# A new hand-laid order of steps for a four-block kernel on eight cores

## The chip, the cores and the metric

The kernel runs on the 8 cores of one Trainium2 chip. The batch of 32 samples is split, 4 samples to a core, and every core runs the same program on its own samples. The metric is the device time in microseconds (us) of the slowest core.

## The reference

The input `x` has 32 samples of 96 channels by 32x32 points (1024 tokens). It goes through four blocks, each of the form `x = x + block(gn(x))`, where `gn` is a group norm with 32 groups:

```
x = x + _L0(_gn(x))   # depthwise 3x3 conv, BatchNorm, 1x1 conv -> q (1024 queries), k, v (256 keys); 6 heads of 16; softmax; out
x = x + _L1(_gn(x))   # attention over channels: 96x96 per sample, 8 heads, softmax, out
x = x + _L2(_gn(x))   # Mamba: in_proj 96->384, conv of 3 taps, silu, dt/B/C, scan over 1024 tokens, 192x16 states, gate, out
x = x + _L3(_gn(x))   # clustering: 16 centres per region, cosine, sigmoid, argmax, aggregate and hand back, out
```

The scan of the third block is the bulk of it: `h = exp(dt*A)*h + dt*u*B`, `y = sum over states of h*C`, for 192 channels and 16 states.

## The kernel before

All arithmetic is written once per sample as small steps, and the steps of one sample fall into six **lanes**, each a chain of Python generators, one generator for each engine:

- **F** (first): group norm, the depthwise convolutions and q, k, v of block 0 (`first_pe`, `first_dve`, ...). 21 steps of PE and 15 of DVE a sample.
- **A** (second): the scores' maxima, the exponentials and the output of block 0. 63 steps of PE, 29 of DVE. Its last PE step is `proj`, its last DVE step is `res0` (L705).
- **V** (mid): block 1 and the projections of block 2 up to dt and dt*u (`mid_pe`, `mid_dve`, `mid_act`, `mid_pool`). About 44 steps of PE and 41 of DVE a sample. Its PE part has 12 convolution steps (L859) and 4 more of the same size (L864) in a row; its last PE steps are `dt0` and `dt1` (L883), its last DVE steps the four `log1p` (L1072), behind which POOL makes `dt` and `dtu` (L1100, L1105).
- **C** (scan): 48 tiles a sample of 128 x 512. For each tile PE broadcasts B into PSUM (`b`, L1464, one step), DVE multiplies it by dt*u (`in`, L1489) and scans (`h`, L1497), two steps, ACT makes the decay (L1478), POOL multiplies by C (`hc`, L1515), and SP loads C's rows into `cx`. `b` of tile n waits for `h` of tile n-2; `h` of tile n waits for `hc` of tile n-3.
- **Y** (sums): PE adds up `hc` over the states in the bank `yb` (L1545, 52 steps a sample), DVE gates the four sums (L1553).
- **B** (back): block 3 and the result. 41 steps of PE and 46 of DVE a sample; it needs the gated sums of its sample.

Lane by lane the samples follow each other 0, 1, 2, 3: F of samples 2 and 3 needs the `res0` of the sample before it (it shares the bank `w0`), A needs F, V needs A, C needs V, B needs Y. So the path through the program leads over `res0` of samples 1, 2 and 3, then over V of sample 3, then over the scan of sample 3 and at last over B of sample 3, which has nothing beside it.

What sets the order on an engine is neither a queue nor priorities at run time: the dictionary `ORDER` holds for every engine a string of letters, one for each step, and `run` takes the next step of the lane that the letter names:

```
for lane in ORDER[name]:
    next(lanes[lane], None)
```

An engine works strictly in that order. Where the next letter's step has to wait, all that stands behind it waits too. The strings have 1079 letters for PE, 944 for DVE, 622 for ACT, 320 for POOL and 236 for SP. Within a lane the order is fixed by the generator; the strings only set how the lanes are shuffled together.

## Time and profile before

| | |
|---|---|
| median of 3 runs | 916.79 us (915.81 to 920.46) |
| the profiled execution's own time | 916.7 us |
| its span on the slowest core (core 5) | 914.9 us |
| busy in it: PE / DVE / ACT / POOL | 744.9 / 626.8 / 453.5 / 370.2 us |
| spans of the eight cores | 906.2 to 914.9 us |
| mean granted clock of PE, by core | 0.844 to 0.857 |

The chain that ended last goes through PE for 44% of the span, DVE for 29%, ACT for 10%, "issue" for 7%, POOL for 4% and DMA for 4%. The milestones of the trace, from the span's start: the scan's first `in` at 208 us; `res0` of samples 1, 2 and 3 done at 242.8, 418.1 and 610.3 us; the first `in` of the scans of samples 1, 2 and 3 at 375.0, 560.8 and 728.7 us; the last scan done at 846 us; from 850 us on lane B of sample 3 alone.

### The profile page before, as it was taken

The page shows a single profiled execution, that of the slowest core. Times are in us where ns is not written, and L with a number is a line of the kernel's source. Part 1 is how long each engine was busy: PE and PEld are TensorE (multiplying, and loading weights), DVE is VectorE, ACT ScalarE, POOL GpSimd, SP SyncE. Part 2 cuts the span into 40 slices and gives each one's busy share as a digit, 9 for nine tenths or more (in the row PEclk, how much of TensorE's full clock was granted, in tenths as well). Part 3 has the DMA queues.
Part 4 walks back from the last instruction along what each step waited for, and adds up shares of the span by engine and source line. Part 5 has one row for each costly group of instructions (what it writes and reads, how often), then busy time and mean ns, then how long its engine had stood idle before and what let it go on. Part 6 is the DMA issues. An engine that isn't in the chain of part 4 may idle for free.

```text
span 914.9 us, 7750 instructions; the slowest of 8 cores (906.2 to 914.9 us)
## 1 busy us (share of the span) xinstructions
PE 744.9 (81%) x2371; PEld 309.4 (34%) x2371; DVE 626.8 (69%) x993; ACT 453.5 (50%) x687; POOL 370.2 (40%) x336
## 2 busy tenths in 40 slices
PE   4697587878888997989999989988689878688454
PEld 1341142212243432233544433334343323243233
DVE  3352083027669899887779969979947799999332
ACT  2206413669343379764444777745439544532141
POOL 5150100007483236764723438444433665575011
PEclk9888756956798999998989979979888899979675
DMA  6311400042225453332262323423215234333000
GB/s 147 71 27 35 65 1 19 0 76 66 78 70 146 105 91 95 98 98 71 79 131 71 71 79 92 118 74 104 71 55 92 75 101 115 104 78 114 0 0 18
DMA packets 35765, 68.64 MB, mean 75 GB/s; under 512 B 2964, under 2 KB 5652, under 8 KB 35596
## 3 DMA queue, kind: packets, MB, share of 16 engines
q1 hardware_dynamic: 35724, 68.14, 29.4%
q8 instruction: 19, 0.31, 0.2%
q14 instruction: 22, 0.18, 0.1%
HBM read 60.38 MB, written 7.60 MB: 74 GB/s over the span
## 4 chain that ended last, share of the span: by engine, by line
PE 44%; DVE 29%; ACT 10%; issue 7%; POOL 4%; DMA 4%; SPq 2%; POOLq 0%; DVEq 0%; ACTq 0%
DVE h L1497 11%; PE yb L1545 8%; DVE bb L1489 5%; PE w L504 4%; PE v L859 3%; DVE neg L685 3%; PE bb L1464 2%; PE v L883 2%; PE w L561 2%; PE w L592 2%; PE w L567 2%; ACT P L633 2%; PE w L590 2%; PE w L533 1%; ACT dA L1478 1%
## 5 line engine op out<-in xcount | busy, mean ns | idle before, releaser
L1515 POOL TENSOR_TENSOR hc<-h,cx 128x512 f32<-128x512 f32 x192 | 240.9, 1258 | 284.6 <-DVE h L1497 237.7
L1545 PE MATMUL yb<-hc,w_early 128*128 128x512 f32 x384 | 219.2, 676 | 23.9 <-POOL hc L1515 23.7
L1478 ACT ACTIVATE dA<-dt_first,neg_a 128x512 f32<-128x512 f32 x128 | 90.9, 719 | 100.5 <-DVE h L1497 100.1
L1497 DVE TENSOR_TENSOR_SCAN h<-dA,h,bb 128x512 f32<-128x512 f32 x96 | 122.4, 1275 | 11.5 <-ACT dA L1478 3.3
L1497 DVE TENSOR_TENSOR_SCAN h<-dA,bb 128x512 f32<-128x512 f32 x96 | 116.7, 1216 | 10.9 <-ACT dA L1478 3.5
L1545 PEld LDWEIGHTS yb<-hc,w_early 128*128 128x128 f32 x384 | 73.4, 210 | 95.5 <-POOL hc L1515 54.0
L1489 DVE TENSOR_TENSOR bb<-bb,dtu_first 128x512 f32<-128x512 f32 x128 | 87.4, 683 | 25.1 <-PE bb L1464 21.3
L1464 PE MATMUL bb<-bcs,sel 128*128 128x512 bf16 (+1 forms) x256 | 81.0, 429 | 21.8 <-DVE h L1497 21.4
L1478 ACT ACTIVATE dA<-dt,neg_a 128x512 f32<-128x512 f32 x64 | 45.0, 717 | 49.1 <-DVE h L1497 48.7
L685 DVE TENSOR_REDUCE neg<-w 128x2 f32<-128x512 f32 x84 | 53.7, 682 | 17.3 <-PE w L533 16.7
L633 ACT ACTIVATE P<-w 128x512 f32<-128x512 f32 x80 | 47.7, 596 | 33.6 <-PE w L567 33.3
L1464 PEld LDWEIGHTS bb<-bcs,sel 128*128 128x128 bf16 (+1 forms) x256 | 20.4, 107 | 112.3 <-DVE h L1497 64.6
L567 PE MATMUL w<-Q,K 99*128 99x512 bf16 x80 | 36.1, 451 | 26.4 <-ACT P L633 16.9
L1489 DVE TENSOR_TENSOR bb<-bb,dtu 128x512 f32<-128x512 f32 x64 | 43.7, 682 | 14.6 <-PE bb L1464 14.6
L504 PE MATMUL w<-xpad,taps_q 96*96 96x512 f32 x108 | 51.0, 629 | 3.2 <-ACT xpad L458 3.2
L859 PE MATMUL v<-g,win_taps 96*128 96x512 f32 x96 | 46.1, 608 | 1.1 <-ACT g L458 1.1
L1100 POOL TENSOR_TENSOR dt_first<-g,turn 128x512 f32<-128x512 f32 x8 | 11.4, 1448 | 71.2 <-DVE g L1072 71.2
L705 DVE SCALAR_TENSOR_TENSOR xin<-w,w_early,xin 96x1024 f32<-96x1024 f32 x4 | 5.1, 1278 | 48.4 <-PE w L592 48.4
L533 PE MATMUL w<-K,Q 96*128 96x256 bf16 x168 | 32.3, 306 | 5.2 <-DVE neg L685 2.4
L748 POOL TENSOR_TENSOR o<-o,P 128x512 f32<-128x512 f32 x12 | 14.9, 1267 | 52.7 <-ACT P L649 52.7
L725 POOL TENSOR_TENSOR kv_work<-xpad,taps_kv 96x256 f32<-96x256 f32 x36 | 22.3, 623 | 31.4 <-ACT xpad L458 29.7
L561 PE MATMUL w<-P,v 128*32 128x512 f32 x192 | 29.9, 700 | 2.3 <-ACT P L633 2.0
(382 smaller groups left out, 1178.1 us busy)
## 6 DMA issues: line engine op xcount, KB each, us to landing
cx<-c_rows SPq DMA_DIRECT2D x192, 256.0 KB
Q<-q_parts SPq DMA_DIRECT2D x24, 192.0 KB, 5.1
c_rows<-low SPq DMA_DIRECT2D x4, 512.0 KB, 7.1
q_parts<-P SPq DMA_DIRECT2D x9, 192.0 KB, 3.0
xin<-in_x SPq DMA_DIRECT2D x4, 384.0 KB, 7.0
out<-xc SPq DMA_DIRECT2D x4, 384.0 KB, 4.3
w_late<-in_late SPq DMA_DIRECT2D x1, 1513.5 KB, 10.5
K<-k_parts SPq DMA_DIRECT2D x24, 48.0 KB, 4.5
```

The costliest lines, as they stand in the source:

```text
L504: i = nc.tensor.matmul(q[0:C, half * HT:(half + 1) * HT], taps[:, tap, :], xp3[:, a:a + 16, b:b + W], start=(tap == 0), stop=(tap == 8))
L561: i = nc.tensor.matmul(wide[0][r:r + 32, :], v[p][:, kt, hd, :], P[(4 * g + i) % PBUF], start=(kt == 0), stop=(kt == 1))
L567: nc.tensor.matmul(banks[n % len(banks)], K[:, hd, kt * 128:(kt + 1) * 128], Q[:, hd, half * HT:(half + 1) * HT], start=True, stop=True).t ...
L633: nc.scalar.activation(P[n % PBUF], banks[n % len(banks)], ACT.Exp).then_inc(at.act.done(f"P{n}"), 1)
L685: nc.vector.tensor_reduce(neg[:, 2 * j:2 * j + 2], MAX_BANKS[s][j % len(MAX_BANKS[s])].rearrange("q (n k) -> q n k", n=2), axis=X, op=ALU. ...
L859: i = nc.tensor.matmul(bank[half], win[:, tap, i2 * 128:(i2 + 1) * 128], g2[:, tap + half * HT:tap + half * HT + HT], start=(tap == 0), st ...
L1464: i = nc.tensor.matmul(bb[rows, columns(n % 2)], sel[:, state:state + 1].broadcast_to([128, rows.stop - rows.start]), bcs[p][:, columns(ha ...
L1478: nc.scalar.activation(dA[n % DBUF][:, :], dt[p][i2][:, columns(half)], ACT.Exp, scale=neg_a[:, k:k + 1]).then_inc(sc.act.done(f"decay{n}" ...
L1489: nc.vector.tensor_tensor(product, product, dtu[p][i2][:, columns(half)], ALU.mult).then_inc(sc.dve.done(f"in{n}"), 1)
L1497: nc.vector.tensor_tensor_scan(state_window(n), dA[n % DBUF][:, :], product, carried(n) if half else 0.0, op0=ALU.mult, op1=ALU.add).then_ ...
L1515: nc.gpsimd.tensor_tensor(hc[n % HCBUF][:, :], state_window(n), cx[n % CBUF][:, :], ALU.mult).then_inc(sc.pool.done(f"hc{n}"), 1)
L1545: nc.tensor.matmul(yb[:, :], ident, hc[n % HCBUF][:, :], start=False, stop=n in GROUP_END).then_inc(ys.pe.done(f"sum{n}"), 1)
```

## The change

Only the strings of `ORDER` change. Each engine's new string has as many letters of each lane as the old one, so every instruction, tile, wait and transfer stays; what changes is which lane's step comes when. The new strings were laid with the durations that the trace of this kernel shows. The first letters that differ are the 217th of PE, the 174th of DVE, the 122nd of ACT, the 56th of POOL and the 45th of SP; in the trace of before these come at 222.7 us on PE, 241.5 us on DVE, 218.3 us on ACT and 231.0 us on POOL.

```diff
--- before.py
+++ after.py
@@ -182,37 +182,37 @@
 ORDER = {
     "pe": (
         "FVFFFFFFFFFFFFFFFFFFFFVVFFFFFFFAAAAFFAAAAFFAAAAFFAAAAFFAAAAFFAAAAFFFFAAAAAAAAAAAAAAAAAAAAAAAAAAAAAAAAAAAAAAAAAAAVVAAVVAA"
-        "AAAAAVAAVAAVAVAVAVAAVAAVAAVVVVAAAVVAVVAAAVVAVVVAVVAVVAAVVAVVAVVAVAAVVVVAVVAAVVAACCAAAAAACAACCAAYYCACYYYCYYCYCCAAAACYCYYF"
-        "YCFVVYCVVYCYFFFFFFFFFVVCCYYVVVVCYVYVFCCYFFFFFFFFFVCCYYYVCVVYCYCVVYCVVYCYCYVVAAVVVAAVVAAVVAACVCAAVVAAVYAACVVCAAVYYCAAYYCA"
-        "AVVVAACVYAAYCVVYYCYVAACVYCYCAYCAYACAYBYCBYAAAACACAYAACACAYACAAAYACAYAACAYACYACAABACBYACYYAYYCAACBBYYCYYACCBBYYCYCCAAAACY"
-        "BCYYFBYVVBCFYCVVYYFFFFFFFFFVVCBVVVVCCBVBBVCBYCYYBCYFBCYYFFFFFFFFFVBCCYYVBYVVBCYBBVVBCVVBBYCYCAAYAAVVVAAVBCBAAVCAAVVVCAAV"
-        "YYAAVVCAAVVYAAVVAAVYBAACBBAABYYCVVVVCAACBCVYVBCYYYACVVACBBBABYCAYBACYYAABACYYYCBAYABBAAACACAYAACAYACBABCYAAYACYYACBBYAYC"
-        "BBAACAYYACYACYCBAABCYYCABCYYCYCYCAACAACYBYYBBVVCBBYYCBVVYBCYBCBYVVCBYCVVVVBCVYYVCBYCBYBBCYCYBVBCVYCVVCYYCVVYYCVVYCBBCBBY"
-        "YVVVVVVVVVVVCVVCVBCVVCBCYYYCVVCVVBBBCBVVCBYCVVYBYYCYYBYYCYYBBYBBCYCYCBBYCBBCYYCYCYCBYBCBYCYCYCYCBCYYCBBCBBYYBCBCYBYYCBYC"
-        "BYBCBYCBYBBCYCYCBBCYYCYCYCYCCYYCCBBBBCYCBYYBCYYCBCBBBYYCBCYYYCCYYBYCYBCYCBBYCYYYBBBBBBBBBBBBBBBBBBBBBBBBBBBBBBBBBBBBBBB"),
+        "AAAAAVAAVAAVAVAVAVAAVAAVAAVVVVAAAVVAVVAAAVVAVVVAVVAVVAAVVAVVAVVAVAAVVVVAVVAAVVAACCAAAAAACAACCAAYCCYYAYCYYCYYCYCCAAAACYCY"
+        "YFYCVVYFCVVYCYCYFFFFFFFFFVVCCYYVVVVCYVCYVCFCYYCFFFFFFFFFCCYYVYYCVYVVCYCYVVCYVVCYCYCYAAVVVAAVVAAVVAAVVAAVVAAVVAAVCAAVVCAA"
+        "YCYAAYYAAVVVAAVCCYYVVAACCYVVYCYAABBYACCYAYACYCYAAAAACAACACAAYAACYACYYACACBBAACYAYCYABBYYACYBBAACYACYAYACYAACYCBYABCYCYBC"
+        "CAAAACYYFYVVFYBVVCYBBBBCFFFFFFFFFVVBCCYVVVVBCVYYVBCFCBYYFFFFFFFFFVBCCYYVBYVVBCYBBBVVCYVVCYAACBAABVVAAVVAAVVCAAVVVAAVVVAA"
+        "VCVCAAVVYAAYBACABBAVAVVAAVCCBYYVVCYYYAAVVCBYYCAYCBACYYAYCYYABBBABAACBACYACYABAACABYACBBACYYAACACYYACBABCYAACAYYYACBBYYAC"
+        "YBBAACAYCAYACYAACYCBYABCYCYBCCAAAACYYYCVVYBVVCYBBBBCYCYYVVBCCYYVVVVBCVCYVBCYYBCYBBCBYBCVBBVYVVCYCYVVCBBVVYCYCYYVVVVVVVVV"
+        "VVVVCVCVBVCBCBBYYCVVVVCBYYVVCCBYYVVCCBBBBYCBYYYCYYCYBYCBCYBBYCCYYBBCYCYYCBBYCBBYCYCYCYCBYCBYCBYCYCYCYCBCYBBBBCCYYBYCBYCY"
+        "BYCBYCBYBCBYCBYBBCYCYCBBCYYCCYYCYCCYYYCBCBBBYYCBCYBCYYCBBCBBYCBCYYYYCBYCBYCBBYYYBBBBBBBBBBBBBBBBBBBBBBBBBBBBBBBBBBBBBBB"),
     "act": (
         "FFFVFFFFFFFFFFFAFAFAAAAAAAAAAAAAAAAAAAAAAAAAAAAAVVVVVVVVVVAVAVVAAAAVVVAVVAAVAVAVAAAVVAVVAVVAVAVVAVAVVVAAAVAVAVAVCVACCAVA"
-        "VVCCCACCACCCCCCCFFCVVVCFCCVVVCVVCCFFVVCCVFFVCVFCCCVVVCCVVCCVVVVCVCVVVVCCCVCVVVVVCVACACVVVCAVACCAVAVAVACCAACACAAACAACAAAC"
-        "ACAAACAACACACACACACCCABCBBCCCBBCBBCBFFCVVVBBFCCVVVBCVVCCVBVCBCFFBVCCFFVBFVBCBBBCBVVVCBBCVVCVCBVCVCVVVVCVVBCCVCAVACBCVVVV"
-        "ABVCAVVABVAVACCCAVACVACAVAAACACAACACACAACAACACABABBCACACBBACBCABCCABCCCBBCCBCBCBVCVVBCBVVBCVCBCVBVCBCVVBCBBCVCVCVBCCCVVV"
-        "CCVVBCCVVVVVCVBCVVVBCCCVCVBCVVVVVVVVVVVCVCCCCCCCBBBCCBBCBCBCBCBBCCCBCCBCBCBBCBCBCBBCBCBBCCCCBCCCCCCCBCBCBCCCBCCCCCCBBBBB"
+        "VCVCCCACCACCCCCCCCFVFVVCCFVVCCVCVCVCCFFVVCCCVFFCVFVCCCCVVVCCVVCCVVVVVVVVVCCCVVCVAVAVVCVVAVAVCVACCAVACCVAAVACACAACAAACACA"
+        "CACACAACAACACABBBCAACACBBABCCABCCBCCBBFFCBVCFVVCBCVVVBCVBVCCVVBFFBCCVFFVBFVBCBBCBBCVVVCVVBVCVVCVCVVVVVCCCVVBCVVVVVAACVVV"
+        "BVACCAVABCVACABVACCACAACAAACACACACACACACAAACACACABBBACACACBBABCCABCCBCCBBCCBVVVCCVVBCCVBCVCVBCBVVCBBCBVBBCVVCBBCCVCVVBCV"
+        "VCVCVVVVVCVVVBCVCBVCCCVVBVVCVVVBVCVCCVVCCCVCCCCCCBBBCCCBBCBCBCBCCBBCCCBCCBCBCBCBBCBCBBCBCBBCCCCBCCCCCCCBCBCBCCBCCCCBBBBB"
         "BBBBBBBBBBBBBBBBBBBBBB"),
     "dve": (
         "VFVFFVVVVVVFVVFFVVVVFFFFFVVFFFVFVVFVFFFFFFFFFFAAAAAAAAAAAAAAAAAAAAAAAAFAAAAFFFAVAAVVAAVVVAAVAAVVAAVVAAAAAAAAAAAAAAAVAAAV"
-        "VVVVVVVVVVVVVVVFVFFVVVVVVVVVCCVCCCCVVCCCCCCCCCCCCCCCCACVFCFFVVCCFVCFVVFCFFCVCVCVCVVCCYCCCCVCFCVCVCVVVVVVVCCFFCFCVCVCVVCC"
-        "VCVVCVCVCVFVVCFFCCCAAAAAAAACAACAACCAACCAACCAACYAACCAACCAAVACACACACVCVCCCCCCVYCCCVVVVBCCCCCCCCCCCCCCCCCYCCCCBCBCBBCCCCCBC"
-        "BBCCCCCCCBCBCBCBBCCBABVBCFVVCFFCVCFVVBFYFBCFFVBCVBCVBCVVBCCCCCCVCCVCVCVBVCVFVBVCVCVCCFFBCFBCVBVBVVCVBVVCBCVBCVCVBCVVBAAB"
-        "CAABCCAACAABCAACBAABCAAYBAABAACCAACAACAABACACACACCCCVCCCCCVCVCCYCCBBBVCCCBVVVBVCCCCBCCCCCYCCBCBCBBCCCBCBBCCBCBCBCBBCCCBC"
-        "BCBCCCCCCCCBCBCCBCBCBCBAYVCVVCCVCVVCCBVCVBVCVVCBBCCCCBCCBCCVBCVCVBVBCVBVBCVBCVBVCVCCBCCCCVBVBVVYCVCVVBCBCVCVCVCVVCCBCCCC"
-        "CCCCCCCCCCCCVCBCBYBVCVBCCVBYVVVVBCCCCBCBCBBCCBCBBCCCBCBCBCBBCCBCBCBCCCBCBCBCBCBCBCCCCCCCCCBYCBCCBCCBCBCCBBCCBCBCBCBCBCBC"
-        "CCBCCCBCBCCCCBCBCCCCCCCBYCCCCCCCCCCCCBCBCYBCCCBCCCBCCCCBCCYBBBBBBBBBBBBBBBBBBBBBBBBBBBBBBBBBBBBBBBBBBBBB"),
+        "VVVVVVVVVVVVVVVFVFFVVVVVVVVVCCVCCCCVVCCCCCCCCCCCCCCCCCCACVCFVVCFFVCVVCCFVCFVCFVCFFVVCCCYCCCCCCCCVCCFVCVCVCVCVVVVCVCFFCFC"
+        "CVCVCVVCVCVVCCCVCVFVCVVFFCCCCYAAAAAAAAAAAAAACAACCAACAACCAAAAAACACAVCCCCCVVYCCCBCVCCCVVVVCCCCCCCCCCCCCCYCCCBCBCBBCBCBBCCC"
+        "CBCBCBCBBCCCBCBCBCCCCCCBCBCBABVFBVVFFYBVCFVVCFCFCFFCVCVCVVVCBCCCBCCVCVFVBVBVCVCVCVVVCFFBCFBCVBVBVVCVBCVVBCBCBVCVBVAVVACA"
+        "ABCAACBAABAACCAABCAABAACCAACAACAACCAACACAYAVABCVCVCCCCCCVCCCVYVVVCCCCBCBCBCCBCCBCCCCCBCCCYCCCBCBCBBCCBCBBCCCCBCBCBCBBCCC"
+        "BCBCBCCCCCCBCBCBABVBCVVYBVCVVCCCCVCVVVVCCCCCBCCCCCBCVCVBVCVBVCVBVBVCVCVBCBCBCCVBVBCVVBCVBVVCCBCVCVCVYVVBCBCCBBCCCCCCBCCC"
+        "CCCVCCCCVCCVYCCBCVBCBCVVCBCVCBVCCCCYBCCCCBCBCBBCBCBBCCCBCBCBCBBCCCBCBCBCCCCBCBCCBCBCBCBCCCCCYCCCCBCCBCCBBCCBCCBBCCBCBCBC"
+        "BCBCBCCCBCCCBCBCCCCYBCBCCCCCCBCCCCCCCCCCCYBCBCBCCCBCCBCCCBYBBBBBBBBBBBBBBBBBBBBBBBBBBBBBBBBBBBBBBBBBBBBB"),
     "pool": (
-        "FFFFFFFFFFFFFFFFFFFFFFFFFFFFFFFFFFFFAAAVVVVVCCCVVVVCCCCAAACCCCCCCFFFCFFCFFFFFFFFFFFFCFVCCCCCCCCCCCCCCCCCCCCCCCCCVVVCVCVV"
-        "CVCVCCCCCCCCCCCCCAAACCCCCCFFFCFFCFFFFFFFFCFFVFFCFCCCCCCCCCCCCBCBCCCCCCCCCCCCVVVVCCVVVVCCCCCCCCCCCCCCCAAACCCCCCCCCCVCCCCC"
-        "CCCBCBCCCCCCCCCCCCCCVVVVVCVCVCVCCCCCCCCCCCCCCCCCCCCCCCCCCBCCBCCCCCCCCCCCCCCCCCBB"),
+        "FFFFFFFFFFFFFFFFFFFFFFFFFFFFFFFFFFFFAAAVVVVVCCCVVVVCCCCCAAACCCCCCCCFFFCFFCFFFFFFFFFFCFFVFCCCCCCCCCCCCCCCCCCCCCCCCCVVVVVV"
+        "VVCCCCCCCCCCCCCCCCCAAACCCCCFFFCFFCFFFFFFFFFFCFFVFCCCCCCCCCBCCBCCCCCCCCCVVVVCCVVCVCVCCCCCCCCCCCCCCCCAAACCCCCCCCCCCVCCCCCC"
+        "CCCCBCBCCCCCCCCCCCVVCVCVCVCVCCVVCCCCCCCCCCCCCCCCCCCCCCCCCCCCBCCBCCCCCCCCCCCCCCBB"),
     "sp": (
-        "FFFAAFAFAFFFAAAAVVCCCCCCCCCCCCCCCCCCCCCCCCCCFFAFFCAVCACCCCCCCCCCCVVCCCACCCCCCCCCCCCCCCCCCCCCCCCCCCCCCCCCCCCCFFFAFACACCCC"
-        "CCCCCCVVCACCCCCCBCCCCCCCCCCCCCCCCCCCCCCCCCCCCCCCCCCCCCCCCCCCCCCCVCCCBCCCCCCCCCCCCCCCCCCCCCCCCCCCCCCCCCCCCCCCCCCCCCBB"),
+        "FFFAAFAFAFFFAAAAVVCCCCCCCCCCCCCCCCCCCCCCCCCCCCCCFCFFAFACVCACCCCCCCCCVVCCACCCCCCCCCCCCCCCCCCCCCCCCCCCCCCCCCCFFFAFACACCCCC"
+        "CCCVVCCACCCCCCCBCCCCCCCCCCCCCCCCCCCCCCCCCCCCCCCCCCCCCCCCCCCCVCCCCCCBCCCCCCCCCCCCCCCCCCCCCCCCCCCCCCCCCCCCCCCCCCCCCCBB"),
 }
```

## Rows read from the trace of the kernel before

**Rows 1.** The page's part 1, busy time by engine.
```profile
PE 744.9 (81%) x2371; PEld 309.4 (34%) x2371; DVE 626.8 (69%) x993; ACT 453.5 (50%) x687; POOL 370.2 (40%) x336
```

**Rows 2.** Windows by stage, columns in its first line.
```profile
core 5: us, PE busy (x) PEld busy (x) DVE busy (x) ACT busy (x) POOL busy (x), PEclk, DMA share, GB/s
208.00:242.80 34.80, 29.02 (x60) 8.69 (x53) 24.61 (x27) 26.75 (x32) 24.14 (x19) 0.65 0.24 71
242.80:418.10 175.30, 155.83 (x478) 59.39 (x477) 147.17 (x210) 101.40 (x150) 90.81 (x82) 0.91 0.39 99
418.10:610.30 192.20, 177.65 (x608) 75.37 (x607) 161.84 (x252) 115.29 (x178) 95.44 (x83) 0.92 0.34 88
610.30:729.40 119.10, 104.32 (x332) 48.45 (x331) 92.81 (x139) 66.91 (x97) 48.95 (x37) 0.87 0.29 78
729.40:849.70 120.30, 96.17 (x296) 39.12 (x294) 111.08 (x153) 47.83 (x75) 69.33 (x55) 0.91 0.34 97
```

**Rows 3.** DVE's waits between 208 and 850 us: total, times, longest.
```profile
DVE bb L1489 <- PE bb L1464: 35.8, 17, 11.2
```

**Rows 4.** Timeline of DVE: start, us, line, [idle before <- releaser].
```profile
241.52 1.28 DVE L705 SCALAR_TENSOR_TENSOR xin<-w,w_early,xin 96x1024 f32<-96x1024 f32 x1 [4.26 <-PE w L592]
...
264.48 0.70 DVE L1489 TENSOR_TENSOR bb<-bb,dtu_first 128x512 f32<-128x512 f32 x1 [5.12 <-PE bb L1464]
...
438.41 0.70 DVE L1489 TENSOR_TENSOR bb<-bb,dtu_first 128x512 f32<-128x512 f32 x1 [4.03 <-PE bb L1464]
...
463.67 0.70 DVE L1489 TENSOR_TENSOR bb<-bb,dtu_first 128x512 f32<-128x512 f32 x1 [5.62 <-PE bb L1464]
...
683.27 0.70 DVE L1489 TENSOR_TENSOR bb<-bb,dtu 128x512 f32<-128x512 f32 x1 [11.23 <-PE bb L1464]
...
697.63 1.28 DVE L1497 TENSOR_TENSOR_SCAN h<-dA,h,bb 128x512 f32<-128x512 f32 x1 [3.29 <-ACT dA L1478]
```

**Rows 5.** Chain of waits, 600 to 735 us: start, us, what.
```profile
615.48 0.82 PE bk L1169 x8
...
618.43 0.66 PE bk L1183 x2
...
673.41 9.49 PE v L859 x22
...
718.95 1.72 PE yb L1545 x4
...
724.01 2.97 POOL dt_first L1100 x2
```

**Rows 6.** Groups of DVE by line, 208 to 850 us: xcount | busy, mean ns | idle.
```profile
L1497 DVE TENSOR_TENSOR_SCAN h<-dA,h,bb 128x512 f32<-128x512 f32 x96 | 122.4, 1275 | 11.5 <-ACT dA L1478 3.3 <-POOL hc L1515 0.8 <-DVE bb L1489 0.5
...
L1489 DVE TENSOR_TENSOR bb<-bb,dtu_first 128x512 f32<-128x512 f32 x128 | 87.4, 683 | 25.1 <-PE bb L1464 21.3 <-POOL dtu_first L1105 3.8
...
L685 DVE TENSOR_REDUCE neg<-w 128x2 f32<-128x512 f32 x48 | 30.6, 680 | 4.2 <-PE w L533 4.2
```

**Rows 7.** Groups of PE by line, the same stretch.
```profile
L1464 PE MATMUL bb<-bcs,sel 128*128 128x512 bf16 (+1 forms) x254 | 80.0, 428 | 21.8 <-DVE h L1497 21.4
...
L533 PE MATMUL w<-K,Q 96*128 96x256 bf16 x96 | 15.5, 274 | 0.6 <-DVE neg L685 0.4
```

**Rows 8.** Timeline of DVE around the start of sample 3's scan.
```profile
710.55 1.20 DVE L1062 SCALAR_TENSOR_TENSOR y<-y,g 128x1024 f32<-128x1024 f32 x1
...
717.93 2.25 DVE L1062 SCALAR_TENSOR_TENSOR y<-y,dtu 128x1024 f32<-128x1024 f32 x1
...
723.25 1.28 DVE L1072 SCALAR_TENSOR_TENSOR g<-g,y 128x512 f32<-128x512 f32 x2
724.44 3.08 DVE L1072 SCALAR_TENSOR_TENSOR dtu<-dtu,y 128x512 f32<-128x512 f32 x2
...
728.69 0.70 DVE L1489 TENSOR_TENSOR bb<-bb,dtu_first 128x512 f32<-128x512 f32 x1 [0.56 <-POOL dtu_first L1105]
```

**Rows 9.** Timeline of POOL, the same moment.
```profile
715.38 5.92 POOL L1515 TENSOR_TENSOR hc<-h,cx 128x512 f32<-128x512 f32 x4 [7.58 <-PE yb L1545]
```

## The prediction

> **What bounds the kernel now.** I read the busy shares first, then the windows by stage, then the waits of the busiest engines, and last the chain and the timelines at the places that these pointed to. No engine is full over the whole span: PE is busy 81% of it and DVE 69% [rows 1]. The windows show why that average misleads [rows 2]. Up to 208 us nothing of the scan can run, and that stretch is the same in both orders. From 850 us on lane B of sample 3 runs alone (914.9 - 849.7 = 65 us), also the same. Between them lie 642 us in which six lanes share the engines. There PE is busy 29.0, 155.8, 177.7, 104.3 and 96.2 us of 34.8, 175.3, 192.2, 119.1 and 120.3, and DVE 24.6, 147.2, 161.8, 92.8 and 111.1 of the same. So PE has 8 to 20% of a stage free and DVE 8 to 29%, and DVE's free time in the five stages adds up to 641.7 - 537.5 = 104 us. That is all that an order can win.
>
> What makes DVE idle is mostly PE's order: `in` (L1489) waited 35.8 us for `b` (L1464), 17 times, up to 11.2 us at once [rows 3]. The timeline shows the pattern [rows 4]: PE's string holds a run of letters F or V ahead of a C. Of lane C PE is only two tiles ahead, so DVE works off what it has and stops. The longest is at 683.27 us: 11.23 us idle, while PE did 9.49 us of V's convolutions (22 records, two a step, so 0.86 us a step) on the chain [rows 5].
>
> **The change, part by part.** Nothing is added or removed, so no instruction has a new price by itself. What can be worked out is how much work of the other lanes stands ahead of the milestones of the path: `res0` of samples 1, 2 and 3 (each closes an F and A pair that the next sample needs), V of sample 3, the scan and B of sample 3. I counted the letters in PE's strings between the last A of sample 0, 1, 2 and 3 (the 63rd, 126th, 189th and 252nd A), and the same in DVE's (the 58th, 87th and 116th A, the 289th C). The prices on PE: a Y step 0.86 us (four records take 1.72), a V or F step 0.86, a B step between 0.41 (eight records of L1169 are two steps in 0.82) and 0.66 (L1183), where I take 0.6 for the mix [rows 5]; a b step at most 80.0 / 192 = 0.42 us, taken as 0.4 [rows 7]. On DVE: a scan tile is 0.68 + 1.27 = 1.95 us, so a C letter 0.98 on the mean, a gate or a maximum 0.68 [rows 6].
>
> Stage 1, from 208 us to `res0` of sample 1: in the last part of it PE takes 11 instead of 10 letters C and 9 instead of 8 Y, +0.4 + 0.9 = +1.3 us. DVE takes two more C letters (+2.0), which its 4.26 us wait for PE before `res0` hides [rows 4]. I take +1.3; the bounds are 0, where PE waited anyway, and 2.0.
>
> Stage 2, to `res0` of sample 2: PE C 52 to 53, Y 56 to 57, B 8 to 11: +0.4 + 0.9 + 1.8 = +3.1. DVE's work grows alike (one C letter and five small B letters). Taken +3.1, bounds 0 and 3.1, since stage 2 has 19 us of PE's time free [rows 2].
>
> Stage 3, to `res0` of sample 3: PE C 52 to 48, Y 56 to 52, B 44 to 41: -1.6 - 3.4 - 1.8 = -6.8. DVE: 103 to 96 C and 54 to 46 B letters, about -6.9 - 2.4 = -9.3. PE is busy 92% of this stage, the fullest of all [rows 2], so I take PE's -6.8 in full; bounds -9.3 and 0.
>
> Stage 4, from there to the first `in` of sample 3's scan: up to V's `dt0` step (PE's 177th V) PE has 27 C, 26 Y and 27 B letters before and 24, 26 and 22 after: -1.2 - 3.0 = -4.2 us on a stretch where the chain is nearly all PE [rows 5]. Against it, behind V's last long wait DVE now has ten C letters instead of three and five B letters instead of two ahead of `log1p3`, about 7 us more work, in a stretch that took 19 us (to 728.69) with 14 us of work [rows 8]; 21 us of work don't fit, so 2 us come back. Net -2.2. The bounds are -6 (all of it fits) and +3 (DVE's extra letters delay `log1p`, on which POOL's `dt` waits).
>
> Stage 5, the scan of sample 3 and the tail: sample 2's last gate and the first residual half of its lane B, 0.68 each, stand behind the first `in` instead of ahead of it: +1.4. DVE is busy 111.1 of 120.3 us here, nothing hides them [rows 2].
>
> Sum: 1.3 + 3.1 - 6.8 - 2.2 + 1.4 = -3.2 us. It is made against the profiled execution, 916.7 us with a span of 914.9 and 1.8 us around it, 0.1 us below the median of the runs. So 916.7 - 3.2 = 913.5 us.
>
> **The stalls behind long runs on PE.** The sum counts work, so it is right only if the stalls stay as large as they are. As a cross-check I took for each run of other letters ahead of a `b` PE's time, less one scan tile of DVE and less what DVE's string holds for itself around that tile. For the four marked stalls of before this gives 5.4, 6.4, 8.0 and 9.7 us, the trace shows 5.12, 4.03, 5.62 and 11.23 [rows 4], so it is good to about 2.5 us. Over all runs of over 4.5 us it gives 53 us before and 49 us after. The largest new one is ahead of b of tile 34 of sample 0: 29 letters (14 A, 14 V, 1 Y), 14 x 0.86 + 0.86 + 14 x 0.32 [rows 7] = 17 us at most, where before the same work had C letters inside. DVE has 14 maxima and a gate there, 10.2 us, and a tile of 2, so 4 to 5 us stay idle. The long run at V of sample 3 stays, 13 instead of 11 V letters, but DVE has 3.6 us more beside it. The difference of 4 us is within the rule's own error, so it adds nothing to the sum.
>
> **A rule on POOL and DVE.** At 717.93 the softplus step L1062 took 2.25 us while POOL ran `hc` for 5.92 us from 715.38; its twin at 710.55, with POOL waiting, took 1.20 [rows 8, 9]. L1072 shows the same: two in 1.28 us, then two in 3.08 while POOL adds. The scan itself stays at 1.22 to 1.28 us with POOL beside it. The Trainium skill (GPSIMD Engine Reference, section 1, Specifications) says that GpSimd's SBUF interfaces are shared with VectorE, with contention for DVE instructions with two SBUF inputs; the trace agrees with it. By that rule the new order, which puts C letters between V's `log1p` steps, would have POOL at work beside the first two L1072 as well. From the rows that costs 2 x (1.54 - 0.64) = 1.8 us, and with it the time would be 915.3; without it, 913.5. I keep it out of the sum, since four halves that are apart may also miss POOL's.
>
> **The rivals.** *Slower: the F and A chain paces stage 3, not the filler.* If `res0` of sample 3 comes when its own steps have run through (conv, q to DRAM and back, maxima, exponentials), then taking 6.8 us of other lanes' work out of the stage brings nothing, while the extra work elsewhere and the 4.3 us stall at tile 34 stand: 1.3 + 3.1 + 0 - 2.2 + 1.4 + 4.3 = +7.9, 924.6 us. For it: DVE has 30 us free in the stage. Against it: PE has 15 of 192. Even without the stall the sum turns to slower from the point where less than 3.6 us of the 6.8 arrive.
>
> *Much faster: the stalls of stage 4 fill.* DVE is idle 26 us there, 11.23 behind V's run and 3.29 behind ACT [rows 2, 4]. In the new order V's run comes three tiles earlier in the scan (ahead of tile 131 instead of 134) and DVE has 3.6 us beside it, and scan letters lie where it waited for V's end. If of the 11.23 us only 2 are left, stage 4 gains 9 and the other stages 1.0 (1.3 + 3.1 - 6.8 + 1.4), together -10.0, 906.7 us. Against it: PE's own work in the stage, to `b` of the next scan's first tile, grows by two C and six Y letters, 6.0 us.
>
> *Nothing: the orders are worth the same.* All work is conserved, the first 216 letters of PE are identical, and the two strings differ by shifts of one to five tiles; each stage would then give back elsewhere what it wins, 916.7 us, with a scatter of 3 us either way. That the change does not do what it says can't be, since only letters moved.
>
> **How the numbers follow.** The forecast, 913.5 with its own range of 911 to 916, gets 0.35; the rival of no gain 0.25; the faster one 0.2; the slower one 0.2. A measurement of this kernel can tell about 0.5% from no change, 4.6 us, so the bounds are 912.2 and 921.4. Faster: 0.2 from the fast rival, 0.12 of the forecast's 0.35 and 0.05 of the scatter, 0.37. Slower: 0.18 of the slow rival and 0.04 of the rest, 0.22. The same: 0.41. The range, with one in ten left out on either side, is 903 to 924.
>
> **What would show it.** `res0` of sample 3 at about 608 us (610.3 + 1.3 + 3.1 - 6.8), `res0` of sample 2 at 422, the first `in` of sample 3's scan 116.2 us behind `res0` of sample 3 instead of 118.4, and from it to the end 187.6 instead of 186.2. A stall of DVE of 4 to 5 us at tile 34 of sample 0, about 50 us behind its `res0`, and one of 7 to 9 us at tile 131. The slow rival shows in `res0` of sample 3 still 192 us behind that of sample 2; the fast one in stage 4 under 110 us. I am wrong in kind if the idle time of DVE between 208 us and the start of the last scan changes by more than 8 us, since then it was the stalls and not the share of work that decided.

## The result, and the profile after

The new order took 908.0 us (median of 14 runs, 902.0 to 933.7) beside 916.6 us for the order of before in the same session (median of 14, 915.0 to 920.5). Some executions are slow (one die late at a lower granted clock, or over 1.5% above the kernel's fastest; 4 of the 14 of after, 2 of the 4 of `best_warm_pre`), and ratios and intervals leave them out, while times in us are medians over all unless said otherwise. The ratio of after to before is 0.9876, 95% interval 0.9853 to 0.9900. The forecast was 913.5 us and a gain of 0.35%; the gain is 1.2%.

The profiled execution took 904.08 us. The cores of after lie further apart than those of before. On the mean of the executions that the ratios use, the span of the median core was 911.7 us before (timed beside the first experiments) and 895.1 after, that of the slowest 916.4 and 904.6. So the typical core won 16.6 us and the slowest, which is the time, 11.8. The spans by core of after:

```profile
core 1: 888.0 us, clock 0.873
...
core 3: 902.2 us, clock 0.852
...
core 5: 890.0 us, clock 0.861
```

Core 3 is late already at its first `in` (211.9 us instead of 206.7 on the median core) and took 35.0 us for stage 1 where six others took 31.8. I read core 5 in both kernels, as in the rows of before. The page's part 1 of after shows that no engine got other work (it is the slowest core's, to be read beside [rows 1]):

```profile
PE 734.4 (81%) x2371; PEld 304.4 (34%) x2371; DVE 627.9 (70%) x993; ACT 452.0 (50%) x687; POOL 371.1 (41%) x336
```

DVE has 627.9 instead of 626.8 us of work, PE 10.5 us less with the same 2371 instructions. That is the first sign of something that the forecast had left out: PE's clock. The windows by stage of after, core 5, split like [rows 2] at the end of `res0` of samples 1, 2 and 3, at sample 3's first `in` and at its last gate (columns in the first line):

```profile
core 5: us, PE busy (x) PEld busy (x) DVE busy (x) ACT busy (x) POOL busy (x), PEclk, DMA share, GB/s
206.95:238.73 31.78, 26.47 (x65) 8.43 (x58) 26.47 (x29) 27.42 (x33) 25.31 (x20) 0.76 0.23 75
238.73:424.43 185.70, 163.60 (x490) 61.28 (x489) 150.56 (x216) 103.21 (x155) 89.50 (x82) 0.88 0.36 94
424.43:598.03 173.60, 159.86 (x585) 69.18 (x584) 154.26 (x238) 110.95 (x170) 91.43 (x80) 0.96 0.35 94
598.03:704.81 106.78, 94.70 (x329) 42.61 (x328) 93.51 (x143) 66.79 (x98) 52.40 (x38) 0.95 0.30 81
704.81:827.18 122.37, 100.44 (x303) 41.67 (x301) 113.53 (x157) 48.69 (x75) 71.20 (x56) 0.90 0.35 106
827.18:890.05 62.87, 31.45 (x128) 20.86 (x128) 22.49 (x53) 16.01 (x29) 4.67 (x2) 0.65 0.02 7
```

Since PE's clock has two levels, 1.2 and 2.4 GHz, a PEclk of 0.95 means that a tenth of the stretch ran at half clock. I call 2 x (1 - PEclk) x length the half-clock time. In stage 4 it was 2 x 0.13 x 119 = 31 us before [rows 2] and 2 x 0.05 x 107 = 11 us after.

One core can mislead, so here are the medians over the eight cores of each profile (stage 5 from sample 3's first `in` to the end; "start" is all ahead of the scan's first `in`):

| kernel | start | stage 1 | stage 2 | stage 3 | stage 4 | stage 5 | span |
|---|---|---|---|---|---|---|---|
| before | 207.0 | 34.8 | 175.1 | 192.4 | 114.4 | 186.4 | 911.3 |
| after | 206.7 | 31.8 | 187.1 | 176.7 | 106.7 | 182.2 | 891.7 |
| s1_new | 207.1 | 31.8 | 171.7 | 192.3 | 114.4 | 186.5 | 904.6 |
| after_tailwarm | 206.8 | 31.8 | 188.0 | 176.6 | 106.7 | 182.1 | 893.0 |
| runs_split | 207.5 | 35.4 | 190.4 | 179.2 | 107.8 | 184.6 | 900.1 |
| s123_new | 207.4 | 31.8 | 187.5 | 179.2 | 120.0 | 188.1 | 915.2 |
| s45_new | 207.3 | 34.3 | 175.8 | 192.5 | 104.5 | 184.4 | 900.2 |
| s1_s45_new | 207.7 | 34.1 | 171.7 | 192.4 | 104.2 | 184.3 | 896.8 |
| s345_new | 206.8 | 34.8 | 174.5 | 189.4 | 107.2 | 183.8 | 897.1 |
| s4_front | 207.1 | 34.2 | 175.6 | 192.7 | 119.3 | 185.3 | 914.4 |
| before_split4 | 206.2 | 34.8 | 175.1 | 192.5 | 113.7 | 186.5 | 909.3 |
| before_warm | 207.9 | 31.6 | 173.0 | 192.5 | 114.1 | 182.8 | 901.8 |
| best_warm | 207.1 | 32.2 | 170.8 | 192.4 | 102.8 | 180.1 | 888.4 |
| best_warm_pre | 198.4 | 32.3 | 171.2 | 192.4 | 102.8 | 181.0 | 878.4 |

After against before: -3.0, +12.0, -15.7, -7.7 and -4.2 us, where the forecast had +1.3, +3.1, -6.8, -2.2 and +1.4. Each row is one profiled execution, and a stage can differ between executions of the same letters: `after_tailwarm` has those of after up to the tail, and its stages 2 and 3 took 364.6 us together, those of `s123_new` 366.7, of after 363.8.

DVE's waits of after, core 5, 207 to 827 us (engine, line, waited for: total us, times, longest), beside [rows 3]:

```profile
DVE bb L1489 <- PE bb L1464: 34.0, 13, 6.5
DVE y L1553 <- PE yb L1545: 7.7, 4, 5.3
```

DVE stood before `b` for 35.8 us before and for 34.0 after, while the five stages got shorter by 21.5 us (641.7 to 620.2). The long stall is smaller (11.23 us in [rows 4], now 4.45), others took its place. The timeline of DVE, after, core 5 (start, us, line, [idle before <- releaser]):

```profile
259.59 0.70 DVE L1489 TENSOR_TENSOR bb<-bb,dtu_first 128x512 f32<-128x512 f32 x1 [6.52 <-PE bb L1464]
...
442.63 0.70 DVE L1489 TENSOR_TENSOR bb<-bb,dtu_first 128x512 f32<-128x512 f32 x1 [5.02 <-PE bb L1464]
...
663.16 0.70 DVE L1489 TENSOR_TENSOR bb<-bb,dtu 128x512 f32<-128x512 f32 x1 [4.45 <-PE bb L1464]
```

The chain of waits of after, core 5, 598 to 705 us, has the run of V's convolutions as its longest piece, as before [rows 5]:

```profile
651.49 10.44 PE v L859 x24
```

The run is two steps longer than before, 24 records for 22, and the stage is 11.6 us shorter all the same.

### The profile page after: what moved, and what is told of

Its sections match the earlier page's. It is cut to its first block, busy times and chain, and to the rows that moved or that the text cites. A ratio compares the mean times of both kernels' runs of the same rounds, so it can differ in the third digit from the quotient of the medians.

```text
span 902.2 us, 7750 instructions; the slowest of 8 cores (888.0 to 902.2 us)
## 1 busy us (share of the span) xinstructions
PE 734.4 (81%) x2371; PEld 304.4 (34%) x2371; DVE 627.9 (70%) x993; ACT 452.0 (50%) x687; POOL 371.1 (41%) x336
## 4 chain that ended last, share of the span: by engine, by line
PE 41%; DVE 33%; ACT 11%; issue 7%; DMA 4%; POOL 2%; SPq 1%; DVEq 0%; POOLq 0%; ACTq 0%
DVE h L1497 15%; DVE bb L1489 7%; PE yb L1545 5%; PE w L504 5%; PE v L859 4%; DMA Q<-q_parts 3%; PE w L533 2%; PE w L561 2%; ACT P L633 2%; PE v L883 2%; PE bb L1464 2%; DVE neg L685 2%; PE w L567 2%; PE w L590 1%; PE w L592 1%
## 5 line engine op out<-in xcount | busy, mean ns | idle before, releaser
L1545 PE MATMUL yb<-hc,w_early 128*128 128x512 f32 x384 | 214.7, 659 | 25.6 <-POOL hc L1515 24.9
L1497 DVE TENSOR_TENSOR_SCAN h<-dA,bb 128x512 f32<-128x512 f32 x96 | 116.8, 1216 | 13.3 <-ACT dA L1478 5.3
L1489 DVE TENSOR_TENSOR bb<-bb,dtu_first 128x512 f32<-128x512 f32 x128 | 87.3, 682 | 28.9 <-PE bb L1464 25.4
L1545 PEld LDWEIGHTS yb<-hc,w_early 128*128 128x128 f32 x384 | 70.5, 203 | 88.2 <-POOL hc L1515 51.2
L685 DVE TENSOR_REDUCE neg<-w 128x2 f32<-128x512 f32 x84 | 54.0, 682 | 25.6 <-PE w L533 24.9
L1464 PEld LDWEIGHTS bb<-bcs,sel 128*128 128x128 bf16 (+1 forms) x256 | 19.5, 105 | 118.7 <-DVE h L1497 64.5
L859 PE MATMUL v<-g,win_taps 96*128 96x512 f32 x96 | 51.6, 676 | 0.0
L1100 POOL TENSOR_TENSOR dt_first<-g,turn 128x512 f32<-128x512 f32 x8 | 10.6, 1344 | 72.3 <-DVE g L1072 72.3
L748 POOL TENSOR_TENSOR o<-o,P 128x512 f32<-128x512 f32 x12 | 14.9, 1269 | 57.8 <-ACT P L649 57.8
## 6 DMA issues: line engine op xcount, KB each, us to landing
w_late<-in_late SPq DMA_DIRECT2D x1, 1513.5 KB, 10.2
```

The costliest lines, as they stand in the source:

```text
L685: nc.vector.tensor_reduce(neg[:, 2 * j:2 * j + 2], MAX_BANKS[s][j % len(MAX_BANKS[s])].rearrange("q (n k) -> q n k", n=2), axis=X, op=ALU. ...
L859: i = nc.tensor.matmul(bank[half], win[:, tap, i2 * 128:(i2 + 1) * 128], g2[:, tap + half * HT:tap + half * HT + HT], start=(tap == 0), st ...
L1464: i = nc.tensor.matmul(bb[rows, columns(n % 2)], sel[:, state:state + 1].broadcast_to([128, rows.stop - rows.start]), bcs[p][:, columns(ha ...
L1489: nc.vector.tensor_tensor(product, product, dtu[p][i2][:, columns(half)], ALU.mult).then_inc(sc.dve.done(f"in{n}"), 1)
L1497: nc.vector.tensor_tensor_scan(state_window(n), dA[n % DBUF][:, :], product, carried(n) if half else 0.0, op0=ALU.mult, op1=ALU.add).then_ ...
L1545: nc.tensor.matmul(yb[:, :], ident, hc[n % HCBUF][:, :], start=False, stop=n in GROUP_END).then_inc(ys.pe.done(f"sum{n}"), 1)
```

## The experiments

All are timed beside the order of before on the same chip (its medians there 918.1 to 918.4 us). A cut takes from one order each engine's string up to the step that it had begun at the named milestone, and puts behind it what is left, in the sequence of the other. In the diffs, + is the kernel tried and - the one that it is cut from.

**s1_new: the new order up to `res0` of sample 1, then the old.** The last letters of the stage on PE:

```diff
-CCAAAAAACAACCAAYYCACYYYCYYCYCCAAAACYCYYFYCFVVY
+CCAAAAAACAACCAAYCCYYAYCYYCYYCYCCAAAACYCYFYFVVY
...
```

> The new strings up to res0 of sample 1 (about 239 us) and from there the old ones, with the letters already taken left out. Theory P (the gain sits at single places, in stalls and in PE's half-speed stretches, and what a stage wins there stays won): stage 1 falls from 34.8 to 31.8 us as in the trace of after, the other stages keep the old 174.8, 192, 114 and 186 us, so the span of a typical core falls by 3 us and the time by about 3, to 913.5. Theory W (the gain comes from which stage carries which share of the work, and a stage that ends sooner only moves the waits): no change, 916.5, with the 3 us back as idle time of DVE in stage 2.

915.9 us, ratio 0.9981 (0.9941 to 1.0021). The interval holds 1, so the time alone can't be told from no change; the stages can. Stage 1 got 3.0 us shorter, not 1.3 longer, and stage 2, in old letters less the C and the Y on PE and the two C on DVE that stage 1 had already taken, 3.4 us shorter. On the mean the slowest core won 2.6 us, the median core 5.8: two of eight cores keep the long stage 1. Where the 3.0 us come from stands in the rows of PE. Timeline of PE around `proj` (L590, L592), before, core 5:

```profile
232.84 0.44 PE L1464 MATMUL bb<-bcs,sel 128*128 128x512 bf16 x1 [1.99 <-DVE h L1497]
233.64 1.99 PE L590 MATMUL w<-o,w_early 128*96 128x512 f32 x2 [0.35 <-POOL o L748]
235.56 2.02 PE L592 MATMUL w<-o,w_early 64*96 64x512 f32 x2
```

and after, core 5:

```profile
232.47 0.39 PE L1464 MATMUL bb<-bcs,sel 128*128 128x512 bf16 x1 [1.48 <-DVE h L1497]
233.26 1.07 PE L590 MATMUL w<-o,w_early 128*96 128x512 f32 x2 [0.41 <-POOL o L748]
234.26 1.10 PE L592 MATMUL w<-o,w_early 64*96 64x512 f32 x2
```

The same matmuls took 1.99 us a pair at half clock and 1.07 at full. They start at about the same time, 0.38 us apart, and `res0` waits for eight of them: 4 x 0.93 = 3.7 us. The stage's PEclk went from 0.65 [rows 2] to 0.76. Ahead of it PE had stood 1.99 us for DVE before and 1.48 us after. The letters change how often this happens, not whether: of the cores with the old letters in this stage and no fillers (five kernels, 40 cores) one ran all eight matmuls at full clock, of those with the new letters (six kernels, 48 cores) 30 did. The one is core 5 of `s4_front`, where PE had stood 2.09 us for DVE, so the length of that wait doesn't settle it. Its timeline of PE:

```profile
234.19 1.07 PE L590 MATMUL w<-o,w_early 128*96 128x512 f32 x2 [0.40 <-POOL o L748]
235.19 1.09 PE L592 MATMUL w<-o,w_early 64*96 64x512 f32 x2
```

It took 31.2 us for the stage with the old letters, where the new ones take 31.8 at full clock.

**s45_new: the old order up to `res0` of sample 3, then the new.**

```diff
-BYYBBVVCBBYYCBVVYBCYBCBYVVCBYCVVVVBCVYYVCBYCBYBBCYCYBVBCVYCVVCYYCVVYYCVVYCBBCBBYYVVVVVVVVVVV
+VVYBVVYBBBBCYCYYVVBCCYYVVVVBCVCYVBCYYBCYBBCBYBCVBBVYVVCYCYVVCBBVVYCYCYYVVVVVVVVVVVVVCVCVBVC
...
```

> The old strings up to res0 of sample 3 (610 us), from there the new ones. Theory P: stage 4 falls from about 114 (118 on the slowest core) to about 107 us and stage 5 from 186 to 182, the stall of DVE at V's convolutions of sample 3 from 11 to under 5 us: the time falls by 9 to 12 us, to 905 to 908. Theory W: the new strings' late part presupposes their early part, the gain is at most the 2.2 - 1.4 us of the prediction, 914.5 to 916.5.

908.5 us, ratio 0.9889 (0.9857 to 0.9921). Nearly the whole gain of after comes with this part, 9.9 us in stage 4 and 2.0 behind it. To part order from clock, take two cores with the same share of half clock. Before, core 5, stage 4 is in [rows 2]: 119.1 us at 0.87. s45_new, core 1, window of its stage 4:

```profile
609.89:718.84 108.95, 99.01 (x320) 45.31 (x321) 89.15 (x136) 65.58 (x96) 50.74 (x37) 0.86 0.29 76
```

Counted from the end of `res0` in both, the stage is 728.69 - 610.34 = 118.35 us before and 108.95 here. So at 29.6 us of half clock in both this kernel's order gives 9.4 us; four other cores, with 9 us of half clock, took 102.6, another 6.4. DVE's wait for `b` is not where it was won. On core 5 of before it was 11.4 us in the stage, 11.23 of it at once [rows 4]; on this core (waits of DVE, 608 to 719 us):

```profile
DVE bb L1489 <- PE bb L1464: 11.9, 4, 6.4
```

The 9.4 us are more than after's own order gives, for this cut leaves fewer letters to the stage: PE has 22 C, 24 Y and 22 B up to `dt0` of sample 3, where after has 24, 26 and 22 and before 27, 26 and 27. For after itself, take core 4 of both kernels, with 20.5 us of half clock before and 20.6 after. The stage took 114.2 and 109.3 us, 4.9 less. Windows up to DVE's `g2shift` of sample 3 (the last step of V's second group norm on DVE, L450) and from there to the end of `dt0`, before:

```profile
605.25:661.55 56.30, 44.78 (x179) 22.60 (x179) 54.53 (x90) 26.41 (x49) 26.90 (x21) 0.94 0.26 78
661.55:694.28 32.73, 32.73 (x103) 14.27 (x101) 18.14 (x24) 22.30 (x30) 9.48 (x8) 0.95 0.28 78
```

and after:

```profile
603.66:655.27 51.61, 42.79 (x167) 19.96 (x165) 49.08 (x88) 24.73 (x47) 22.01 (x18) 0.93 0.30 82
655.27:687.70 32.43, 32.43 (x90) 13.34 (x92) 20.84 (x25) 21.35 (x29) 15.17 (x10) 0.93 0.28 66
```

The order wins 4.7 us up to `g2shift`, where DVE is busy 97% and 95% of the time and has 5.5 us less to do, and 0.3 us behind it. On six of after's cores the stage took another 2 to 3 us less, with 10 to 14 us of half clock.

**s123_new: the new order up to `res0` of sample 3, then the old.**

```diff
-YBBAACAYCAYACYAACYCBYABCYCYBCCAAAACYYYCVVYBVVCYBBBBCYCYYVVBCCYYVVVVBC
+YBBAACAYCAYACYAACYCBYABCYCYBCCAAAACYYCCYBYYBBVVCBBYYCBVVYBCYBCBYVVCBY
...
```

> The new strings up to res0 of sample 3 (598 us), from there the old ones. Theory P: res0 of sample 3 comes 6 us sooner on a typical core (-3.0 + 12.4 - 15.4), stages 4 and 5 keep 114 to 118 and 186 us, the time is 910 to 911. Theory W: the sum of the three stages' work, 2.4 us less, 914.

924.3 us, ratio 1.0070 (1.0038 to 1.0103), slower, against both expectations. Stages 1 to 3 give back 3.8 us, and then stage 4 takes 120.0 and stage 5 188.1. Its stall before V's run is there again in full (waits of DVE, 607 to 729 us, core 5):

```profile
DVE bb L1489 <- PE bb L1464: 12.1, 3, 11.0
```

The late strings of before don't fit the state of the lanes that the new stages 2 and 3 leave; behind the new stage 1 alone (s1_new) they took 114.4 and 186.5 as ever.

**runs_split: after, with a letter C moved into the middle of each of PE's four runs of nine F and into V's last run.**

```diff
-FFFFFFFFFVVCCYY
+FFFFFCFFFFVVCYY
...
-VVVVVVVVVVVVVCVCVBV
+VVVVVCVVVVVCVVVVVBV
```

> The new order with one change on PE alone: in the four runs of nine F letters and in the run of 13 V letters, the next C letter (two in V's run) is taken into the middle of the run, so that DVE has a b to go on with. Theory P: DVE's waits for b behind these runs (6.5, 5.0, 3.7, 2.9 and 4.5 us in the trace of after, core 5) fall by two thirds, 15 us in sum, PE is only shifted by 0.4 us a letter; at least half of that arrives in the time: 7 us under after, 901. Theory W (PE and DVE are both full, what DVE wins there it waits for elsewhere): 908 plus or minus 2.

907.8 us, ratio 0.9868 (0.9786 to 0.9950), as after. The waits did shrink: DVE stood 25.6 us for `b` on core 5 between 207 and 850 us (34.0 in after), 4.3 at most (6.5). The time didn't follow. Only three of eight cores had the short stage 1 in the profile, so its interval still leaves room for a gain of some us.

**before_split4: before, with two letters C moved into V's run.**

```diff
-YVVVVVVVVVVVCVVCVB
+YVVVVCVVVVCVVVVVVB
```

> The order of before with two letters moved on PE: the two C letters behind the run of eleven V letters of sample 3 go into the run, behind its 4th and 8th V. Theory P (DVE's 11.2 us stall behind that run is what stage 4 lost): the stall falls under 4 us, stage 4 from 114 to 118 us to 107, as in the trace of after, and the time to 909. Theory V (V of sample 3 is the path and DVE's stall lies beside it): the stall falls, stage 4 stays at 114 to 118 us or grows by 0.8 us, since PE's two b steps now delay V, and the time is 916 to 917.

916.0 us, ratio 0.9971 (0.9943 to 0.9998). The stall of 11.23 us became three, of 3.61, 1.91 and 4.33 us; the timeline of DVE, core 5:

```profile
676.86 0.70 DVE L1489 TENSOR_TENSOR bb<-bb,dtu 128x512 f32<-128x512 f32 x1 [3.61 <-PE bb L1464]
...
687.21 0.70 DVE L1489 TENSOR_TENSOR bb<-bb,dtu 128x512 f32<-128x512 f32 x1 [4.33 <-PE bb L1464]
```

Stage 4 stayed at 113.7 us (114.4 before), and the time moved by 0.3% (0.02 to 0.6%). The stall was broken up, but not filled: the three pieces add up to 9.85 us of the 11.23. So this run doesn't show what filling it would bring. What tells against the stall is s45_new's core 1 above, 9.4 us shorter with as long a wait for `b`.

**s345_new: the old order up to `res0` of sample 2, then the new**, and **s1_s45_new: s1_new and s45_new in one**, with the old letters in stages 2 and 3.

> The old strings up to res0 of sample 2 (418 us), the new ones behind it. In after stage 2 took 12 us more than before and stage 3 15 us less. If stage 3's gain is only stage 2's loss moved (the new order does in stage 2 what stage 3 then need not do), stage 3 stays at 190 to 193 us here and the whole is s45_new's, 908. If the new stage 3 is better laid by itself, stage 3 is 180 us or less, stages 4 and 5 are 107 and 184 us, and the time is 896 to 900.

> The new strings up to res0 of sample 1, the old ones up to res0 of sample 3, the new ones behind it. If what the two cuts won on a typical core adds up (5.8 us of the new first stage, 10.4 us of the new last two), the span of a typical core is 895.5 us, as in after, and since stages 2 and 3 are the old ones the new shares of work there won nothing: time 901 to 905. If they don't add up, 907 or more.

s345_new: 905.9 us, ratio 0.9866 (0.9838 to 0.9894), nearer the first of its two expectations. s1_s45_new: 901.4 us, ratio 0.9806 (0.9759 to 0.9853). Stages 2 and 3 together: 367.5 before, 363.8 after, 363.9 in s345_new, 364.1 in s1_s45_new and 364.0 in s1_new. So nearly all of the 12.0 us that stage 2 lost and the 15.7 that stage 3 won is one shift of `res0` of sample 2, and the new letters there are worth nothing beside the old ones once the rest is new: with them kept old the kernel is at least as fast as after. The 3.5 us that are left come with the new stage 1 and old letters behind it (s1_new) or with the old stages 1 and 2 and a new stage 3 (s345_new), and don't add up when both are new.

**s4_front: s45_new up to `g2shift` of sample 3, the middle of stage 4, then what is left in the old sequence.**

> The order of before up to res0 of sample 3, then the new order up to g2shift of sample 3 (the first 51 to 58 us of stage 4, in which V's own steps alternate between PE and DVE), then what is left in the order of before. In the run that had the whole new late order, g2shift came 51.3 us behind res0 of sample 3 instead of 57.8 at the same share of half clock, so 6.5 of the 9 us of that stage were won here, and the letters that DVE has ahead of that point carry 53.6 instead of 59.4 us of work. Theory (V's steps stood behind others' letters, on DVE as much as on PE, in this first half): g2shift at 51 to 53 us, stage 4 shorter by 5 to 6.5 us, 108 to 109.5 on the median core, the last stage as before (186.5), the time -0.5 to -0.7%, 912 to 914 us beside 918.4. Rival 1 (the gain is made behind g2shift, where V's long run of convolutions and the steps up to log1p lie, or by PE's clock there): stage 4 at 113 to 115, the time within 0.2%. Rival 2 (work that is put off comes back): stage 4 at 108 but the last stage longer by 4 to 6 us, the time within 0.2%.

922.8 us, ratio 1.0054 (1.0033 to 1.0075), slower, against all three expectations. DVE did finish `g2shift` 52.6 us behind `res0` (core 5, 57.8 before), as the theory had it. But ACT's next step of V, `g2out` (L458), did not follow. Timeline of ACT, s4_front, core 5:

```profile
662.72 0.72 ACT L1478 ACTIVATE dA<-dt,neg_a 128x512 f32<-128x512 f32 x1 [2.71 <-DVE h L1497]
668.13 0.72 ACT L1478 ACTIVATE dA<-dt,neg_a 128x512 f32<-128x512 f32 x1 [4.69 <-DVE h L1497]
670.08 0.72 ACT L1478 ACTIVATE dA<-dt,neg_a 128x512 f32<-128x512 f32 x1 [1.22 <-DVE h L1497]
670.71 1.23 ACT L458 ACTIVATE g<-xres,gnm 96x1024 f32<-96x1024 f32 x1
```

DVE's part (L450) was done by 659.2 us, ACT's string had three `dA` ahead of `g2out`, and these wait for scan tiles of DVE: 11.5 us were lost on an engine that is 50% busy. In s45_new the same step came 1.9 us behind `g2shift` (53.2 and 51.3 us from `res0`, core 1). So what DVE won was lost again behind ACT's letters of another lane; the stage also had more half clock, 34.2 us by the median against 22.5.

**before_warm: the order of before, and fillers on PE.** Matmuls whose result is overwritten, 5 ahead of the wait for `proj`'s input in sample 1, and 5, 8, 8, 40 and 3 ahead of five waits of lane B in the last sample, 69 in all:

```diff
+                if s == FIRST_IN_SCAN and half == 0:
+                    for _ in range(5):
+                        nc.tensor.matmul(bk[:, :], bcs[0][:, 0:128], bcs[0][:, 0:HT], start=True, stop=True)
                 pe.wait_ge(at.pool.sem, at.pool.number(s, f"onA{half}"))
...
+            if last:
+                keep(40, w0[:, 0:HT])
             pe.wait_ge(ba.pool.sem, ba.pool.number(s, "chosen"))
```

> The order of before, unchanged, with extra bf16 matmuls of 512 columns that nobody reads, put where PE waits: 5 ahead of proj of sample 1 (into the idle bank bk), and in lane B of sample 3, which runs alone at the end, 5 ahead of its mean, 8 ahead of the transposes, 8 ahead of cenT, 40 ahead of agg and 3 ahead of out3 (into the idle bank w0). Theory C (PE's granted clock is what the new order won in stage 1 and in the tail): stage 1 falls from 34.8 to 32 us on most cores, the tail behind the last gate from 64.5 to 58 us, together 8 to 10 us, time 908. Theory O (the letters' order itself won it): stage 1 keeps 34.8 us, as the same letters stand in the same places, and the tail stays within 1 us of 64.5: 916 to 918.

908.3 us, ratio 0.9879 (0.9845 to 0.9912): as large a gain as the new order's, with no letter moved. `proj` now runs at full clock on six of eight cores, though PE stood 2.09 us for DVE ahead of it on core 5; stage 1 took 31.6 us there, 33.3 on the other two. Timeline of PE, before_warm, core 5 (L591 is the filler, L593 and L595 are L590 and L592 of before):

```profile
237.42 0.39 PE L1484 MATMUL bb<-bcs,sel 128*128 128x512 bf16 x1 [2.09 <-DVE h L1517]
237.65 1.24 PE L591 MATMUL bk<-bcs 128*128 128x512 bf16 x5
238.72 1.02 PE L593 MATMUL w<-o,w_early 128*96 128x512 f32 x2
```

The tail, 64.5 us at 0.63 on core 5 before, took 60.69 at 0.83 (window of before_warm, core 5):

```profile
841.12:901.81 60.69, 44.19 (x192) 25.88 (x192) 22.49 (x53) 15.93 (x29) 4.68 (x2) 0.83 0.02 7
```

Stage 4 has no filler and stayed at 114.1.

**after_tailwarm: after, with the fillers of lane B only.**

> The new order with the extra matmuls in the tail only. Theory C: the tail falls from 62.9 us (43 us of it at half clock) to about 57, the time to 902. Theory O: no change, 908, or a few us more where an extra matmul delays a real one.

903.1 us, ratio 0.9831 (0.9775 to 0.9886). The tail took 59.7 instead of 62.8 us, with 20 us of half clock instead of 43. Against after the intervals overlap.

**best_warm: s1_s45_new with both sets of fillers**, and **best_warm_pre: more of them ahead of 207 us**, 8 (samples 0 and 1), 14, 18 and 8 (sample 0) small ones ahead of four waits and 2 ahead of each group of score products in sample 1.

> The order of s1_s45_new with the extra matmuls of before_warm (5 ahead of proj of sample 1, 64 in the tail). If order and clock add up: stage 1 31.6 us on all cores instead of on four of eight, the tail 60 us instead of 63, so a typical core 3 to 4 us under s1_s45_new's 897 and the slowest 5 under its 901.4: time 896. If the clock's gain is already in the order: 901.

> As best_warm, and extra matmuls in the first 208 us too, of which 90 to 110 us are at half clock in every run: 8 of 128x128 f32 ahead of the first convolutions of samples 0 and 1, 14 ahead of the exponentials and 18 ahead of proj of sample 0, 8 ahead of dbc of sample 0, 2 ahead of each group of products of sample 1. At the slope that the tail and stage 1 show (0.3 us for each us of half clock) 30 us less of half clock give 9 us: time 887, the first in at 200 us. If those 208 us are set by waits and not by PE: 896, the first in at 205 to 208.

best_warm: 895.0 us (892.3 to 896.8), ratio 0.9740 (0.9710 to 0.9770), and the distance from the median to the slowest core fell to 4.4 us, from 9.5 of after. It beats both kernels. Its time and its tail (59.2 us) are as expected; stage 1 is not: 32.2 us on five cores and 33.9 on three, where 31.6 was expected on all, so the fillers there brought less beside the new letters. best_warm_pre: 888.3 and 889.6 us, ratio 0.9677 (0.9645 to 0.9708); its start took 198.4 us instead of 207.1. The window ahead of the scan's first `in`, core 4 of before:

```profile
0.00:205.90 205.90, 145.88 (x481) 56.39 (x485) 66.05 (x163) 79.36 (x128) 36.98 (x60) 0.77 0.25 51
```

and core 4 of best_warm_pre:

```profile
0.00:195.70 195.70, 150.71 (x609) 74.39 (x609) 66.21 (x162) 79.33 (x128) 36.91 (x60) 0.86 0.26 53
```

The fillers add 128 records of matmuls (609 for 481) and still the stretch is 10.2 us shorter (8.7 us, 207.1 to 198.4, between the medians of best_warm and best_warm_pre).

## Why the prediction was right in sign and range, and where it failed

**The sum.** The sign and the range held, the steps mostly did not. The sum missed one term altogether, PE's granted clock, and the net of stage 4's terms was mis-sized. Of 11.8 us the forecast had 3.2; that the range, 903 to 924, held is owed to its width. The sign was not luck alone, since stage 4's order does give more than was foretold.

**Stage 1, +1.3 foretold, -3.0 measured.** I priced the extra letters C and Y and found DVE's wait of 4.26 us for PE in front of `res0` [rows 4], but did not read why PE was late: its eight matmuls took 2 us a pair, and the window's PEclk of 0.65 stood beside it [rows 2]. s1_new gives the -3.0 with the new letters, before_warm -3.2 with the old, and the timelines show the same matmuls at both levels. That the clock of these matmuls makes the 3 us is shown. The letters that I priced cost little: with all eight at full clock the stage took 31.8 us in the new order and 31.2 in the old, with 20.5 us of half clock 34.1 (s1_s45_new) and 34.2 (core 3 of before). Why the new letters bring the full clock on more cores was not tested.

**Stage 2, +3.1, and stage 3, -6.8.** Measured +12.0 and -15.7; that their sum, -3.7, is the foretold one is luck. Counting PE's letters between two milestones says little where `res0` of sample 2 can move by ten us at no cost to the next. s1_new and s1_s45_new reach the same sum with the old letters, and after's own letters gave 0.8 and 2.9 us less of it in two other profiles (after_tailwarm, s123_new). What exactly holds `res0` of sample 2 back was not isolated (on core 5 the half-clock time of the stage rose from 32 to 45 us and DVE's idle time from 28 to 35). The foretold 422 us for it came out at 424.4, and `res0` of sample 3 at 598.0 instead of 608.

**Stage 4, -2.2, measured -7.7.** At equal clock (core 4 of both kernels) the order gives -4.9, and the other 2.8 us between the medians come with half clock that fell from 22.5 to 10.2 us; the forecast had no clock term. Two sub-steps failed besides. The first term, -4.2, is near the 4.7 us won up to `g2shift`, but it counted PE's letters, and the engine that is full there is DVE, busy 54.5 of 56.3 us: its letters carried 5.5 us less work in after, which I had not counted. The second, +2 from ten C letters ahead of `log1p3`, did not come: from the end of `dt0` to the first `in` of sample 3 it took 25.4 us before and 24.8 after on core 5, 25.2 and 25.3 on core 4, since DVE worked them off where it had waited, with 13.3 us idle in the stage instead of 26.3 [rows 2]. That V's work depends on letters of a third engine too is what s4_front shows.

**Stage 5, +1.4, measured -4.2.** The two small steps cost nothing to be seen. The scan of sample 3 took 119.4 instead of 121.7 us, with 12.6 instead of 22.8 us of half clock, and the tail, with the same letters in both orders, 62.8 instead of 64.5, with 43.5 instead of 49 (medians over the cores). What the clock gives in that scan was not tested; before_warm and after_tailwarm show that the tail gives 3 to 4 us by the clock alone, and why it began better in after was not tested.

**The stalls.** The cross-check said 53 us before and 49 after for the long runs and that they add nothing; DVE's wait for `b` went from 35.8 to 34.0 us [rows 3]. The total held, the places did not. At tile 34 of sample 0 no stall came, for PE ran V's and A's steps of that stretch in turn with DVE's maxima, 0.87 us of waiting each. At V's run it was 4.45 us, not 7 to 9. I had written that I would be wrong in kind if DVE's idle time between 208 us and the last scan changed by over 8 us. It changed by 22, from 104 to 82, so by my own sign I was wrong in kind. But the sign could not tell the kinds apart: DVE's work in the five stages is the same (537.5 and 538.3 us), so its idle time falls by what the stages get shorter, whatever shortens them. And the reason that I gave for such a case, the stalls, is not what the runs show: s45_new's core 1 was 9.4 us faster with as long a wait for `b`, and runs_split took 8.4 us out of these waits without a gain in its time.

**The rule on POOL and DVE.** It foretold two more slow L1072, +1.8 us. DVE's timeline of after, core 5:

```profile
697.11 1.28 DVE L1072 SCALAR_TENSOR_TENSOR g<-g,y 128x512 f32<-128x512 f32 x2
...
700.86 0.67 DVE L1072 SCALAR_TENSOR_TENSOR dtu<-dtu,y 128x512 f32<-128x512 f32 x1
...
703.42 1.46 DVE L1072 SCALAR_TENSOR_TENSOR dtu<-dtu,y 128x512 f32<-128x512 f32 x1
```

and POOL's:

```profile
700.35 2.31 POOL L1515 TENSOR_TENSOR hc<-h,cx 128x512 f32<-128x512 f32 x1
702.62 1.71 POOL L1105 TENSOR_TENSOR dtu_first<-dt_first,u 128x512 f32<-128x512 f32 x1
```

The first two ran at 0.64 us each, though POOL began on `dt_first` (L1100) at 697.86, beside the second; one of the other two was slow, where both had been [rows 8]. At 700.86 it was POOL that paid (2.31 us for an `hc` whose median is 1.27). So these four steps came out 0.9 us shorter, not 1.8 longer.

**The rivals.** The slow one asked for 192 us in stage 3, it took 173.6 on core 5. The fast one, 906.7, is nearest to the time and had stage 4 under 110 us right, but its mechanism, 9 us out of the 11.23 us stall, is not the one that the runs show: DVE's wait for `b` in the stage did fall from 11.4 to 5.0 us on core 5, yet at equal clock the gain lies ahead of `g2shift`, and that stall behind it. That its time came nearest is luck. The one of no gain failed. None of them had the clock in it.

## What to carry to other kernels

Read the PEclk column before pricing a change of order: a stage at 0.65 does most of its matmuls at twice their cost, and 69 filler matmuls in front of waits bought as much here (1.2%) as laying all strings anew. Compare two orders on cores with the same half-clock time, or the clock's share is taken for the order's. A step's release is worth what the next engine's string allows, so count the letters of every engine that the path passes, ACT's too. The one splice within a stage (s4_front) lost; of the five at `res0` four did not lose and one, s123_new, did. A long stall of a busy engine is no proof of a gain: change it alone, see how much of it is really gone, and whether the stage moves.

## What the runs showed of the hardware

The granted clock is part of a schedule. `proj` ran 1.99 us a pair in one kernel and 1.07 in the other (core 5 of both) with starts 0.38 us apart, after waits of PE of 1.99 and 1.48 us, and 1.07 on a core of a third after 2.09 us. In stage 1 of after six cores had 15 us of half clock and took 31.8 us, two had 21 to 22 and took 35.0 and 35.5: one program, eight cores with the same work, two outcomes. Between cores of one kernel a microsecond of half clock cost about 0.5 us in stage 1 of after, (35.0 - 31.8) / (21.3 - 15.0), 0.45 in stage 4 of before, (118.3 - 114.2) / (29.6 - 20.5), and 0.26 in the tail of after, (62.8 - 60.7) / (43.5 - 35.3).

Extra matmuls can shorten a program: 128 of them took 8.7 us off the start between medians, 10.2 on the cores shown, with 61.5 us of half clock there instead of 97.2. In the tail they filled a wait that was there anyway; PE stood 12.67 us for `sim` before, of which 4.05 were left in before_warm. The timeline of PE, before, core 5:

```profile
896.85 3.73 PE L1203 MATMUL v<-sim,xT 128*97 128x128 f32 x16 [12.67 <-POOL sim L1417]
...
906.50 3.73 PE L1241 MATMUL v<-cos,xT 128*96 128x256 f32 x8 [1.49 <-DVE xT L1398]
```

and before_warm, core 5, where L1221 and L1261 are L1203 and L1241:

```profile
885.08 3.73 PE L1221 MATMUL v<-sim,xT 128*97 128x128 f32 x16 [4.05 <-POOL sim L1437]
...
895.17 1.97 PE L1261 MATMUL v<-cos,xT 128*96 128x256 f32 x8 [0.85 <-DVE xT L1418]
```

The second group went from 3.73 to 1.97 us, full clock. The first was 3.73 in both. The 40 fillers ahead of it did run at full clock, but it fell again in the 4.05 us that PE then waited. Windows of before_warm, core 5, of the fillers, of the wait and of the group (PEclk is the third number from the end: 1.00, 0.91, 0.50):

```profile
872.23:881.03 8.80, 8.79 (x42) 3.79 (x39) 4.93 (x7) 3.37 (x3) 2.35 (x1) 1.00 0.00 1
881.03:885.08 4.05, 0.01 (x1) 0.01 (x1) 1.54 (x2) 0.00 (x0) 2.34 (x1) 0.91 0.00 0
885.08:888.81 3.73, 3.73 (x17) 3.73 (x18) 0.00 (x0) 0.00 (x0) 0.00 (x0) 0.50 0.00 0
```

The Trainium skill (TensorE: Matmul & The Clock Gate, HAM oscillation — how this bites in real kernels) tells of a kernel whose waits for DMA between bursts of matmuls bring TensorE's clock back to half each time. The trace agrees for this wait, and in direction for the tail, with 2 x (1 - 0.63) = 74% of it at half clock before and 2 x (1 - 0.83) = 34% with fillers.
